# Layer two's value projection: weights stationary and then transposed, with the work before the first heads reordered

## What was changed

For layer two (`L.v_turned`, true where the values have 128 columns) the value weights become the stationary operand and the activations the moving one: one product of 12 matmuls with 512 columns gives the values of a whole chunk, with dimensions on partitions. ScalarE copies the result to SBUF, TensorE transposes it in four pieces, and ScalarE copies the four tiles into `v_sb` at once. The products and the transposes have places of their own in the list: the values of a chunk are projected among the units of the next chunk. In the second chunk units 5 and 6 come first; `load(0)` is issued behind the store of unit 6 instead of unit 8; the pairs begin at item 13 of 28 instead of item 18 of 36. The first score of layer two waits for all units and all values. The semaphores of the first attention are cleared by SyncE at the end of the FFN phase, and their numbers are free for layer two.

```diff
+        self.v_turned = v_dims == P
+        self.v_steps = NCH if self.v_turned else NT
...
         for c in range(NCH):
-            work += [("unit", c * MT + m) for m in range(MT)] + [("values", c * QPC + t) for t in range(QPC)]
+            units = [("unit", c * MT + m) for m in range(MT)]
+            if not self.v_turned:
+                work += units + [("values", c * QPC + t) for t in range(QPC)]
+            elif c == 0:
+                work += units
+            elif c == 1:
+                work += units[:2] + [("value_rows", 0), units[2], ("values", 0)] + units[3:]
+            else:
+                work += [("value_rows", c - 1), units[0], ("values", c - 1)] + units[1:]
+        if self.v_turned:
+            work += [("value_rows", NCH - 1), ("values", NCH - 1)]
...
-        start = MT + QPC + EARLY_UNITS - 1 + LOAD_SLOTS
+        start = MT + 2 + LOAD_SLOTS if self.v_turned else MT + QPC + EARLY_UNITS - 1 + LOAD_SLOTS
...
-                    sp.wait_ge(v_done, NT // B * ((i - 1) // 2 + 1))
+                    sp.wait_ge(v_done, L.v_steps // B * ((i - 1) // 2 + 1))
...
-                    if at[0] == MT + EARLY_UNITS - 1:
+                    if at[0] == (MT + 1 if L.v_turned else MT + EARLY_UNITS - 1):
                         load(0)
-                elif what == "values" and at[0] in (NT // B - 1, NT // B + QPC - 1):
-                    load(1 + at[0] // (NT // B))
+                elif what == "values" and at[0] in (L.v_steps // B - 1, L.v_steps // B + L.v_steps // NCH - 1):
+                    load(1 + at[0] // (L.v_steps // B))
...
-                if at < SCORE_BANKS:
+                if at < SCORE_BANKS and L.v_turned:
+                    pe.wait_ge(part_lo, L.units)
+                    pe.wait_ge(v_kept, L.v_steps)
+                elif at < SCORE_BANKS:
...
+            def values_by_row(c):
+                if c == 0:
+                    pe.wait_ge(split_lo, qk_jobs + 2 * KD)
+                wait_work_bank("value_rows", c)
+                product(pe, p_work[:, L.work_at["value_rows", c], :],
+                        [(w[2][:, i, :], xT[:, i, c * CH:(c + 1) * CH]) for i in range(KD)]).then_inc(v_done, 1)
+
+            def turn_values(c):
+                pe.wait_ge(rows_kept, c + 1)
+                wait_work_bank("values", c)
+                for i in range(QPC):
+                    turning = pe.transpose(p_work[:, L.work_at["values", c], i * P:(i + 1) * P],
+                                           value_rows[c % 2][:, i * P:(i + 1) * P], C.ident[:, :])
+                turning.then_inc(v_back, 1)
...
+                elif what == "value_rows":
+                    c = at[0]
+                    act.wait_ge(v_done, c + 1)
+                    if c >= 2:
+                        act.wait_ge(v_back, c - 1)
+                    act.activation(value_rows[c % 2][:, :], p_work[:, L.work_at["value_rows", c], :], ACT.Copy
+                                   ).then_inc(rows_kept, 1)
+                elif what == "values" and L.v_turned:
+                    c = at[0]
+                    act.wait_ge(v_back, c + 1)
+                    act.activation(v_sb[:, c * CH:(c + 1) * CH], p_work[:, L.work_at["values", c], :], ACT.Copy
+                                   ).then_inc(v_kept, 1)
...
+    return range(taken[0].num, taken[-1].num + 1)
...
             sp.wait_ge(w_in, 16 * 3 * (GROUPS - 1))
+            sp.sem_clear(used_up)
```

More of the change, by code:

```diff
@@ L287, in attention_phase, with sem @@
         ps = lambda n, s, d: ctx.enter_context(nc.psum_tensor(f"{L.name}_{n}", s, d))
-        sem = lambda n: ctx.enter_context(nc.semaphore(f"{L.name}_{n}"))
+        taken = []
+        def sem(n):
+            taken.append(ctx.enter_context(nc.semaphore(f"{L.name}_{n}")))
+            return taken[-1]
         w_at = [KD * sum(widths[:i]) for i in range(3)]
@@ L330, in attention_phase @@
         qk_done, v_done, v_kept = sem("qk_done"), sem("v_done"), sem("v_kept")
+        if L.v_turned:
+            rows_kept, v_back = sem("rows_kept"), sem("v_back")
+            value_rows = [attn_area.taken_by(f"{L.name}_value_rows{i}", [P, CH], F32, i * CH) for i in range(2)]
         part_hi, part_lo = sem("part_hi"), sem("part_lo")
@@ L633, in sum_up @@
                 if step == 0:
-                    pe.wait_ge(v_kept, NT)
+                    pe.wait_ge(v_kept, L.v_steps)
                 if first and n + qc:
@@ L704, in wait_work_bank @@
                     pe.wait_ge(part_lo, ahead[1] + 1)
+                elif ahead and ahead[0] == "value_rows":
+                    pe.wait_ge(rows_kept, ahead[1] + 1)
                 elif ahead:
@@ L742, in _ @@
                     unit(*at)
+                elif what == "value_rows":
+                    values_by_row(*at)
+                elif what == "values" and L.v_turned:
+                    turn_values(*at)
                 elif what == "values":
@@ L1265, in ffn_group_loads, with ffn_phase @@
             (cut(2, k=GT), down[:, ds(g * GT, GT), :])]
-def ffn_phase(nc, weights, areas, first_w, d_scale, room, scales, x, xT, C, loads):
+def ffn_phase(nc, weights, areas, first_w, d_scale, room, scales, x, xT, C, loads, used_up):
     name = "ffn"
@@ L1591, in program @@
             wo = (wo_stage, Split(v_area.taken_by("wo_hi", [P, KD, D], F32R), wo_area.taken_by("wo_lo0", [P, KD, D], F32R)))
-            attention_phase(nc, L0, xT, q_parts[0], k_parts[0], v_area.whole, attn_area, 0, neg_lambda[0][:, 0:1], C,
+            used_up = attention_phase(nc, L0, xT, q_parts[0], k_parts[0], v_area.whole, attn_area, 0, neg_lambda[0][:, 0:1], C,
                             x_area.taken_by("early_q", [P, 2, TOK], F32R)[:, :, 0:T],
@@ L1619, in program @@
             qkv1_loads.append((wo_stage, by_k(A["L1_attn_Wo_T"])))
-            ffn_phase(nc, w_gud, ffn_areas, first_w, d_scale, attn_area, scales, x_tiles, xT, C, qkv1_loads)
+            ffn_phase(nc, w_gud, ffn_areas, first_w, d_scale, attn_area, scales, x_tiles, xT, C, qkv1_loads, used_up)
         with ExitStack() as layer:
```

## The program it belongs to

```python
q = (x @ Wq.T).reshape(bsz, tgt, 2 * H, HD)
k = (x @ Wk.T).reshape(bsz, tgt, 2 * KVH, HD)      # 128 columns in all
v = (x @ Wv.T).reshape(bsz, tgt, KVH, 2 * HD)      # 128 columns in all
scores = jnp.einsum('bhqd,bhkd->bhqk', q, k) * scale
scores = jnp.where(causal, scores, jnp.finfo(scores.dtype).min)
probs = jax.nn.softmax(scores, axis=-1)
attn_out = jnp.einsum('bhqk,bhkd->bhqd', probs, v)
attn = attn_out[:, 0::2] - lambda_full * attn_out[:, 1::2]
```

## Where the time went without the edit

| what | value |
| --- | --- |
| median of three runs (lowest to highest) | 2338.39 us (2336.61 to 2339.71) |
| time of the profiled execution | 2330.37 us |
| its span | 2328.6 us |
| TensorE busy | 2240.8 us, 96% |
| VectorE, ScalarE, GpSimd busy | 1589.4, 1241.2, 930.9 us |
| mean granted clock of TensorE | 0.978 |
| layer two, first unit and last value tile evicted (start) | 1577.37 and 1669.89 us |
| 1618 to 1628 us: TensorE busy, granted clock | 6.95 of 10 us, 0.66 |
| 1690 to 1695 us: TensorE busy | 2.06 of 5 us |
| 1675 to 1690 us: DMA share in its three 5 us windows | 1.02, 1.05, 1.05 |

### One profiled run, no edit

One profiled execution on the slowest core, in us unless ns is written; L12 is line 12 of the kernel. 1 busy time (PEld: TensorE's weight loads), 2 busy tenths in 40 slices (PEclk: granted clock), 3 DMA queues, 4 the chain that ended last, 5 costly groups with the idle time before them and its releaser, 6 DMA issues. The chain is left out here.

```text
span 2328.6 us, 42022 instructions
## 1 busy us (share of the span) xinstructions
PE 2240.8 (96%) x14576; PEld 1292.5 (56%) x14576; DVE 1589.4 (68%) x3629; ACT 1241.2 (53%) x2486; POOL 930.9 (40%) x767
## 2 busy tenths in 40 slices
PE   8898999999999999799999999978999999999999
PEld 6663333333333333578888888857644444444377
DVE  3247899999999995554444443462589898889567
ACT  3116778787878787341222212251366666666644
POOL 4007888889999999510000000001011212121152
PEclk9999999999999999899999999989999999999989
DMA  6654322242223000220000000004702321220011
GB/s 221 154 131 52 83 29 29 29 55 30 29 29 51 7 2 2 69 73 28 1 27 27 27 27 27 1 1 127 153 14 37 44 43 29 37 44 2 2 46 55
DMA packets 59001, 109.00 MB, mean 47 GB/s; under 512 B 12028, under 2 KB 23292, under 8 KB 58808
## 3 DMA queue, kind: packets, MB, share of 16 engines
q1 hardware_dynamic: 57960, 103.39, 21.4%
q0 software_dynamic: 848, 3.15, 0.4%
HBM read 73.75 MB, written 31.46 MB: 45 GB/s over the span
## 5 line engine op out<-in xcount | busy, mean ns | idle before, releaser
L883 DVE TENSOR_REDUCE l_maxima<-l_p_ring 128x1 f32<-128x512 f32 x1280 | 814.2, 685 | 90.7 <-PE l_p_ring L604 73.3
L816 ACT ACTIVATE l_w_hi_prob<-l_p_work 128x512 f32<-128x512 f32 (+3 forms) x1280 | 600.1, 535 | 217.4 <-PE l_p_work L626 211.8
L604 PE MATMUL l_p_ring<-xT_all 48*128 48x512 f32 (+3 forms) x1680 | 490.8, 419 | 0.0
L626 PE MATMUL l_p_work<-xT_all 50*128 50x512 f32 (+3 forms) x1680 | 471.3, 417 | 0.0
L604 PEld LDWEIGHTS l_p_ring<-xT_all 48*128 48x128 f32 x1680 | 243.7, 186 | 334.2 <-DVE l_maxima L883 204.8
L558 POOL TENSOR_TENSOR l_part<-l_w_hi_prob,l_w_hi_prob 128x1024 f32<-128x1024 f32 x128 | 304.4, 2379 | 186.6 <-ACT l_w_hi_prob L816 147.7
L572 POOL TENSOR_SCALAR_AFFINE_SELECT l_w_hi_prob<-l_w_hi_prob 128x256 f32<-128x256 f32 x256 | 105.7, 419 | 515.8 <-ACT l_w_hi_prob L816 515.8
L558 POOL TENSOR_TENSOR l_part<-x_prob,x_prob 128x1024 f32<-128x1024 f32 x128 | 302.1, 2383 | 20.5 <-ACT x_prob L816 20.0
L626 PEld LDWEIGHTS l_p_work<-xT_all 50*128 50x128 f32 x1680 | 234.9, 185 | 130.0 <-ACT l_w_hi_prob L816 85.4
L816 ACT ACTIVATE x_prob<-l_p_work 128x512 f32<-128x512 f32 x512 | 275.3, 601 | 50.8 <-PE l_p_work L626 50.7
L646 PE MATMUL l_p_work<-l_w_hi_prob,v_all 128*32 128x512 f32 (+3 forms) x1536 | 301.3, 497 | 0.3 <-ACT l_w_hi_sums L769 0.2
(11 more groups left out here) (169 smaller groups left out, 3688.0 us busy)
## 6 DMA issues: line engine op xcount, KB each, us to landing
xT_all<-q_parts SPq DMA_DIRECT2D x180, 128.0 KB
q_parts<-l_part SPq DMA_DIRECT2D x64, 256.0 KB
xT_all<-k_parts SPq DMA_DIRECT2D x90, 128.0 KB
k_parts<-l_part SPq DMA_DIRECT2D x40, 256.0 KB
xT_all<-k_parts SPq DMA_DIRECT2D x90, 64.0 KB
ffn_w<-in_L_ffn_gate_w_T SPq DMA_DIRECT2D x8, 512.0 KB, 3.7
ffn_w<-in_L_ffn_up_w_T SPq DMA_DIRECT2D x8, 512.0 KB, 4.6
ffn_w<-in_L_ffn_down_w_T SPq DMA_DIRECT2D x8, 512.0 KB, 5.5
```

The source lines that it names most:

```text
L604: filling = pe.matmul(p_ring[:, L.bank_at["maxima", n, u, sub] % L.ring, 0:keys], q[i][rows, n % 2, qt * P:(qt + 1) * P], k[i][rows, L.k_h ...
L626: pe.matmul(p_score[:, at % SCORE_BANKS, off:CH], k[i][rows, L.k_head(n), kt * P:(kt + 1) * P], q[i][rows, n % 2, qc * CH + off:(qc + 1) * ...
L816: act.activation(prob[step % L.prob_ring][:, sub, off:CH], p_score[:, at % SCORE_BANKS, off:CH], ACT.Exp, scale=HD ** -0.5).then_inc(exped, 1)
L883: dve.tensor_reduce(to, scores, AX.X, ALU.max).then_inc(freed, 1)
```

## On the chip

The kernel needs nearly the same time, 0.36% less.

The changed kernel took 2329.58 us (median of 7 runs, 2324.7 to 2331.24), the kernel before 2338.2 us (median of 7 runs, 2332.98 to 2341.59). The ratio is 0.9964, with a 95% interval of 0.995 to 0.9977: 8.6 us less.

A forecast was written before the change was run, and what follows sets the result against it. TensorE was taken to set the pace where the change acts. Gains of 6 + 4.5 + 2 - 1 = 11.5 us, less 1.5 us, gave 10 us, so 2328.4 us, with a range of 2321 to 2335 us.

The forecast's parts named there:

- Value work 2.0 us less a chunk: Layer two's values on TensorE: 2.0 us less a chunk, three of four chunks before the last unit, so 6 us earlier.
- 4.5 us of the wait for the first load gone: TensorE's 5.7 us wait at the first pair: load starts two units earlier, so 4.5 us of it go.
- 2 us of slow clock behind that wait given back: Slow clock behind the first load's wait: 0.66 over 10 us lost some 3.4 us, of which 2 us come back.
- 1 us for about two more pairs ahead of the last unit: Before layer two's last unit: about two more pairs now come there, which costs 1 us.
- 1.5 us taken off for the same traffic in less time: DMA traffic: same amount in a shorter stretch, and ScalarE already waited 5.3 us for a store; 1.5 us off the gain.
- The fourth chunk's 2 us turned into a longer wait for the second head's shift row: Behind the last unit: shift row queues behind loads of pairs three and four, so the 2 us count as nothing.
- The strongest way to slower: SyncE's loads ahead of stores delay ScalarE's evictions; TensorE stalls at turns, shift rows late: about 2345 us; slower 0.05.
- The clearing off the path: Clearing of semaphores: claimed to be off the path, with no time counted for it.

## Looking back

### Why the prediction was right in its number, and where its terms were not

The main cause of the 8.6 us is that TensorE spends less time on layer two's values: turning them alone gave 5.9 us by the medians (0.7 to 6.8 us by the interval of the ratio). The spacing of evictions in the trace puts a chunk's values at 5.36 us before (four tiles at 1.34 us) and at 3.21 us after (one product of 2.72 us and four transposes of 0.49 us together), 8.6 us over four chunks. With the values turned and the order left alone the kernel took 2332.5 us against 2338.4 us; with the order alone changed, 2336.8 us, no measurable difference; with the semaphores cleared alone, 2339.5 us, none either. The new order on top of the turned values gave another 2.8 us (2332.5 to 2329.7 us), which is not clear of noise.

That the 8.6 us of value work equal the 8.6 us measured is chance, as a comparison of the changed kernel's trace (2331.08 us) with one of the kernel before near its median time (2337.25 us) shows. These two executions are 6.2 us apart. From layer two's first projection to its first exponential the time fell from 105.0 to 90.8 us, and to the second head's first exponential from 127.8 to 118.1 us. The parts, each read from a row:

| part | us |
| --- | --- |
| value work, 21.4 to 12.8 us | -8.6 |
| wait for the first load, 5.6 to 1.5 us | -4.1 |
| slow clock in the third chunk's values, no longer there | -6.8 |
| new stalls on a row maximum (3.0) and on the copy of a shift row (1.2), less an old one of 0.4 | +3.8 |
| first head's shift row, 10.3 - 8.4 us | +1.9 |
| sum to the first exponential (measured -14.2) | -13.8 |
| second head's shift row, 2.9 to 8.4 us | +5.5 |
| sum to the second head (measured -9.7) | -8.3 |

The rows leave 1.4 us open. The changed kernel began layer two's first projection 1.3 us later (1575.42 and 1574.15 us). From the second head's first exponential to the end of the span the changed kernel took 2.2 us more (635.8 and 633.6 us). That is as much as the clock cost behind its longer wait for the second head's shift row. Windows of 10 us from that exponential on, before and after (granted clock third from the end):

```profile
1702.00:1712.00 10.00, 10.00 (x104) 4.48 (x100) 7.76 (x26) 7.92 (x18) 1.59 (x4) 1.00 0.01 2
```

```profile
1693.50:1703.50 10.00, 10.00 (x92) 4.70 (x91) 6.10 (x16) 6.41 (x15) 1.58 (x4) 0.78 0.01 2
```

At 0.78 over 10 us, 2.2 us were lost.

Step by step:

- Value work 2.0 us less a chunk, with three chunks ahead of the last unit: right. It measured 2.15 us.
- 4.5 us of the wait for the first load gone: right as a wait (4.1 us), too large as a gain. Putting the load back behind unit 8 in the changed kernel made that wait 6.9 us longer and the kernel only 2.9 us slower, because the stores behind the load come in time again and the 3.0 us stall goes. In the kernel before, the new order removed the wait and gained nothing: ScalarE then waited 11.1 us for a store and TensorE 5.2 us for a row maximum. A second deadline lay beside the wait: the store of unit 10 goes out behind the second load, and unit 13 cannot be evicted before it. That eviction came 64.0 us into the phase in the kernel before, and at 63.9 us when later pairs had removed the wait.
- 2 us of slow clock behind that wait given back: wrong. From 1615 to 1635 us the clock cost 3.4 us in both kernels (0.82 and 0.84 in the two 10 us windows before; 0.66 and 1.00 after). What was given back is another slow stretch, 6.8 us, in the narrow value products of the third chunk. The profile that the prediction was read from did not have it. Of four traces with value tiles, the old order and the pairs in their old place, three have it (clocks of 0.54 to 0.84 in the windows from 1640 to 1660 us). With the new order, and with later pairs, the value tiles ran at 0.50 too, but there TensorE had just stalled for 5.2 and 11.5 us, and the clock fell in the stall, so these two traces do not tell what brought it on. Of six traces with turned values five were granted 1.00 in both windows, and the sixth 0.96 and 0.87. That the narrow products bring it on rests on this association; no run isolated what in them does.
- 1 us for about two more pairs ahead of the last unit: it falls away when the sum runs to the first exponential, since both kernels have 40 of these score products ahead of it.
- 1.5 us taken off for the same traffic in less time: under-sized. The new stalls alone cost 4.2 us, and the 3.0 us of them on a row maximum go back to late stores.
- The fourth chunk's 2 us turned into a longer wait for the second head's shift row: the mechanism was right and the size too small. The wait grew by 5.5 us. The row is sent only behind the loads of pairs three and four: 22.9 us after the last unit's eviction before, 25.9 us after, of which the loads took 13.9 and 15.7 us. So 2.9 us came from the traffic behind the last unit, for which nothing was counted, beside the 2.15 us of the fourth chunk's values. With that shift row sent ahead of the loads of pairs three and four, the changed kernel took 2321.0 us, 8.6 us less; the same move gained about 2.5 us in the kernel before, with an interval that just reaches none.
- The strongest way to slower (loads moved ahead of stores hold up ScalarE's evictions, and TensorE stalls): it exists. It took 3.0 us here, not the 17 us it was priced at (2345 us), and it struck the row maxima, not the transposes, whose waits stayed under 1 us. With the pairs begun three items later in the kernel before it took 11.5 us at once, and the kernel was 0.28% slower.
- The clearing off the path: right. From the issue of the last FFN weight load to layer two's first projection 147.6 us pass in the kernel before (first trace) and in the changed one, and 147.9 us with the clearing alone.

So the 10 us forecast and the 8.6 us measured agree better than their parts, and that is luck in part. In the comparison above the value work and the slow clock gave 7.4 us more than was forecast for them (8.6 and 6.8 us against 6 and 2 us), the stalls took 2.3 us more (3.8 against 1.5 us), and the waits for shift rows took 7.4 us where nothing beyond the fourth chunk's 2 us was counted.

### What to carry to other kernels

With a narrow weight matrix, let it stand still and stream the wide operand, and turn the result: twelve matmuls of 512 columns and four transposes took 3.21 us where 48 matmuls of 128 columns took 5.36 us. Where one queue carries loads, stores and small urgent rows in a fixed order, ask of each early load which store it delays and of each bulk load which small row waits behind it; taking one wait of 5.7 us away by reordering alone gained nothing here, since a store behind the next load held ScalarE up instead. Look for the next fixed deadline behind a gain: moving the four small transfers of one shift row ahead of two loads was worth 8.6 us, as much as the change itself.

### What the runs showed that was not expected

One profile is one execution. The executions of the kernel before took between 2326.6 and 2342.8 us. Its first trace, 8 us below the median, lacked a slow-clock stretch that the second had. That stretch cost 6.8 us, and the two executions are 6.9 us apart. In the first the clock was 1.00 from 1635 to 1655 us, and in the second 0.60 and 0.72 between 1640 and 1660 us, behind the same instructions and with TensorE busy 9.90 and 9.57 of 10 us. Two traces of one kernel before a prediction would have shown a term that one could not.
